# Two reloads issued by ScalarE, and the transposes of the next x behind the aggregate's low parts

**Trace summary.** How to read it: one execution, slowest core, us unless ns; L and a number is a source line. 1 busy time by engine, 2 the same in 40 slices (tenths; PEclk the granted TensorE clock), 3 DMA queues, 4 the chain that set the end, 5 groups by cost and what they waited for, 6 DMA issues and landing times.

```text
span 1165.5 us, 14016 instructions
## 1 busy us (share of the span) xinstructions
PE 1137.3 (98%) x5145; PEld 944.7 (81%) x5145; DVE 775.4 (67%) x1025; ACT 505.5 (43%) x808; POOL 71.9 (6%) x101
## 2 busy tenths in 40 slices
PE   9979999999999999999999999999999999999995
PEld 8858888888877888888887888888887888888884
DVE  6776657658768575575777755755777747556576
ACT  6544444444443444444444444444444444444432
POOL 1000000000303000000031100000011300000003
PEclk9989999999999999999999999999999999999997
DMA  9526326325665353251654732514456645144142
GB/s 296 183 57 188 109 73 181 99 82 139 207 195 184 109 181 99 82 172 58 206 185 139 253 97 84 170 61 131 122 167 183 224 135 179 63 120 115 68 143 73
DMA packets 95115, 163.43 MB, mean 140 GB/s; under 512 B 9542, under 2 KB 27472, under 8 KB 95056
## 3 DMA queue, kind: packets, MB, share of 16 engines
q1 hardware_dynamic: 92992, 155.23, 43.2%
q0 software_dynamic: 2064, 7.35, 1.7%
HBM read 117.45 MB, written 12.58 MB: 112 GB/s over the span
## 4 chain that ended last, share of the span: by engine, by line
PE 88%; DVE 3%; DMA 3%; POOL 2%; ACT 1%; issue 1%; SPq 1%; ACTq 0%; DVEq 0%; POOLq 0%
PE slot L484 43%; PE slot L494 33%; PE slot L650 9%; DMA out_dram<-x_res 3%; PE slot L518 2%; POOL x_res L461 2%; DVE x_res L950 1%; DVE node_tiles L929 1%; DMA h_nodes<-in_adj_dram 1%; POOL rstd L452 1%; SPq L367 1%; DVE agg L929 0%; ACT node_tiles L702 0%; PE slot L534 0%; ACT adj_ops L702 0%
## 5 line engine op out<-in xcount | busy, mean ns | idle before, releaser
L494 PE MATMUL slot<-adj_ops,node_tiles 128*128 128x512 f32 x1380 | 320.5, 389 | 1.8 <-ACT rbuf L791 1.8
L494 PEld LDWEIGHTS slot<-adj_ops,node_tiles 128*128 128x128 f32 x1380 | 258.9, 188 | 56.3 <-issue 2.6
L929 DVE TENSOR_TENSOR agg<-rbuf,agg 128x512 fp32r<-128x512 f32 x92 | 59.4, 687 | 133.0 <-ACT agg L702 133.0
L484 PE MATMUL slot<-agg,dzT_hi 128*128 128x512 f32 x384 | 127.6, 393 | 8.0 <-ACT rbuf L770 8.0
L494 PE MATMUL slot<-adj_sums,node_tiles 128*128 128x512 f32 x552 | 128.9, 389 | 0.0
L484 PE MATMUL slot<-agg,w4T_hi 128*128 128x512 f32 x384 | 126.3, 390 | 2.1 <-DVE agg L929 2.1
L484 PE MATMUL slot<-node_tiles,u3T_hi 128*128 128x512 f32 x384 | 126.0, 389 | 0.0
L484 PE MATMUL slot<-agg,w5T_hi 128*128 128x512 f32 x384 | 126.0, 389 | 0.0
L494 PEld LDWEIGHTS slot<-adj_sums,node_tiles 128*128 128x128 f32 x552 | 103.6, 188 | 21.5
L650 PE MATMUL slot<-agg,u5T_hi 128*128 128x512 f32 x368 | 117.0, 389 | 0.0
L1179 DVE TENSOR_TENSOR rbuf<-rbuf,hT 128x1024 f32<-128x1024 f32 x48 | 58.7, 1224 | 75.3 <-ACT rbuf L770 74.9
(11 more groups left out here) (116 smaller groups left out, 1605.6 us busy)
## 6 DMA issues: line engine op xcount, KB each, us to landing
adj_ops<-saved_A SPq DMA_DIRECT2D x45, 2048.0 KB, 9.6
h_nodes<-rbuf SPq DMA_DIRECT2D x368, 64.0 KB, 5.6
x_in<-in_x_dram SPq DMA_DIRECT2D x7, 1024.0 KB, 10.8
hT<-x_res SPq DMA_DIRECT2D x112, 64.0 KB, 2.0
x_res<-in_x_dram SPq DMA_DIRECT2D x7, 1024.0 KB, 5.7
out_dram<-x_res POOLq DMA_DIRECT2D x7, 1024.0 KB, 10.1
saved_A<-adj_ops SPq DMA_DIRECT2D x2, 2048.0 KB, 14.7
weight_rows<-in_L_gnn_w_w_dram SPq DMA_DIRECT2D x3, 512.0 KB, 12.2
```

The lines of the kernel that those rows point to most:

```text
L484: last = nc.tensor.matmul(ps[:, a, :], s, m, start=opens and n == 0, stop=closes and n == len(todo) - 1, skip_group_check=continues)
L494: last = nc.tensor.matmul(ps, node[:, low, cols], mov[:, k, :], start=not adds and k == n == 0, stop=k == KC - 1 and n == 2, skip_group_ch ...
L929: return nc.vector.tensor_tensor(dst, src, hi.bitcast(F32), ALU.subtract)
```

**Old kernel.**

- time, median of 3 runs: 1167.67 us (1167.55 to 1167.79)
- the profiled execution, its time: 1167.32 us
- its span: 1165.5 us
- TensorE busy: 1137.3 us (98%)
- VectorE busy: 775.4 us (67%)
- ScalarE busy: 505.5 us (43%)
- GpSimd busy: 71.9 us (6%)
- granted TensorE clock, mean: 0.992
- DMA `adj_ops<-saved_A`, 45 issues of 2048 KB, median to landing: 9.6 us

**Reference program.**

```python
h = x                                     # adj stands for in_mat and for out_mat
for _ in range(3):
    a_in = einsum('nm,bmd->bnd', adj, h)
    av = concatenate([a_in, a_in], axis=-1)
    z = sigmoid(_lin(av, w3_w, w3_b) + _lin(h, u3_w, u3_b))
    r = sigmoid(_lin(av, w4_w, w4_b) + _lin(h, u3_w, u3_b))
    hv = tanh(_lin(av, w5_w, w5_b) + _lin(r * h, u5_w, u5_b))
    h = (1.0 - z) * h + z * hv
return _layernorm(x + h)
```

**Modification.** The issue of both reloads moves from SyncE's program to ScalarE's: A22 ahead of ScalarE's first copy of a turn, A11 behind its wait for the last block product. VectorE's transposes of the next x's blocks move from ahead of the sum C12 to behind the last low part of the aggregate.

```diff
--- before.py
+++ after.py
@@ -388,11 +388,6 @@
                 i = pos % 2
                 final, fresh, prepare = kind(pos, first, last)
                 n = 2 * p - 1 if pos == 0 else 2 * p
-                if not first:
-
-                    sp.wait_ge(s_A22, DMA)
-                    sp.wait_ge(s_P[1], g)
-                    sp.dma_start(whole_home(STREAM), saved[1]).then_inc(s_A22, DMA)
                 if last and pos == 1:
 
                     sp.wait_ge(s_op_lo["B22"], g)
@@ -411,10 +406,6 @@
                 if final and prepare:
                     sp.wait_ge(s_prep, EXCHANGE * (g + 2))
                     load_x_res(n)
-                if prepare and not first:
-
-                    sp.wait_ge(s_P[4], g)
-                    sp.dma_start(whole_home(STREAM), saved[0]).then_inc(s_A11, DMA)
                 if pos == 1 and not last:
                     sp.wait_ge(s_op_lo["B22"], g)
                     load_x_in(2 * p + 2)
@@ -853,7 +844,9 @@
 
                 def half():
 
+                    act.wait_ge(s_A22, DMA)
                     act.wait_ge(s_P[1], g)
+                    act.dma_start(whole_home(STREAM), saved[1]).then_inc(s_A22, DMA)
                     act.wait_ge(s_op_lo["T1"], g)
                     act.wait_ge(s_T["T2"], g)
                     copy(held_1, X).then_inc(s_held1, 1)
@@ -884,6 +877,8 @@
                     act.wait_ge(s_C12, g)
                     C_hi(0, 1, Y)
                     act.wait_ge(s_P[4], g)
+                    if prepare:
+                        act.dma_start(whole_home(STREAM), saved[0]).then_inc(s_A11, DMA)
                     C_hi(1, 0, X)
 
                 if first:
@@ -1137,8 +1132,6 @@
                     dve.wait_ge(s_P[7], g)
                     dve.wait_ge(s_held5, g)
                     add(held_5, X, held_5).then_inc(s_C22, 1)
-                    if fresh and prepare:
-                        blocks_of_next_x()
                     dve.wait_ge(s_P[3], g)
                     dve.wait_ge(s_held2, g)
                     add(Y, held_2, Y).then_inc(s_C12, 1)
@@ -1146,6 +1139,8 @@
                     C_lo(1, 1, held_5)
                     C_lo(0, 1, Y)
                     C_lo(1, 0, X)
+                    if fresh and prepare:
+                        blocks_of_next_x()
 
                 def sums_of_nodes():
```

**Predicted.** TensorE was taken to set the pace. V from r*h opening 3.9 and 2.7 us later, three turns each, 0.8 us gains already swallowed, gave 11.7 + 8.1 = 19.8 us, taken as 19: 1186.7 us, range 1178 to 1192.

**Outcome.** New time over old: 1.0238, so slower.

The changed kernel takes 1192.79 us (median of 4 runs, 1192.35 to 1202.55) against 1167.61 us (1166.54 to 1167.79) for the kernel before. It is 25 us slower: the ratio of the medians is 1.0216. The ratio over all runs is 1.0238, 95% interval 1.0185 to 1.0290; it is higher because it takes in the run of 1202.55 us, which stands apart from the other three (they lie within 1 us). No other reading here uses that run. The profiled execution has a span of 1190.6 us, 25.1 more than before.

The account below looks back on a forecast made before the run.

Parts of the forecast that it names:

- moving the reloads frees nothing and costs only an issue of 0.6 us: No TensorE wait there ends on a DMA; ScalarE pays an issue of about 0.6 us ahead of its last high part.
- the three waits for the aggregate's low parts: In position-0 turns, low parts queue behind the next x's transposes, which wait for x_res; the change removes them, 2 us at most.
- the late transposes delay the residual: Transposes start 6.4 us (position 5) and 3.6 us (position 0) later; the residual, 19.85 us behind, moves to about 305.7 and 351.8.
- the forecast's own start of 286.0 us: Position 5: transposes follow the low part of C(1,0), which needs the last block product, ending at 284.19; start near 286.0.
- TensorE's opening of V from r*h for chunk 1: Possible at 312.6 and 358.7 instead of 308.7 and 356.0: 3.9 and 2.7 us later, in three turns of each.
- 19 us, not 19.8: Total loss taken as 19 us, since the reload of x_res no longer has A11's 2 MB right behind it.
- the sum of one path: Delay from transposes through residual to V from r*h: 11.7 us in position 5 plus 8.1 in position 0, 19.8 us.
- The strongest way to the other side: Exchange and x_res reload run quicker without A11 on SyncE's queue, only the three waits go: 1165.6 us; faster by over 0.2%: 0.06.

**Why the prediction was right in its direction and wrong in its size.**

**The main cause.** The kernel became 25 us slower (1192.79 against 1167.61 us) because the residual comes late in the six turns whose next turn begins a new x. One buffer, x_res, first holds the next x's transposed blocks until 16 small DMAs have exchanged them, and is then reloaded with the x to be added as the residual. VectorE has the low parts of r*h, which TensorE needs for its last product of the turn (V from r*h), behind that residual. In a position 5 the residual moved from 299.25 to 305.90 us, 6.0 us later once the 0.67 us by which that turn began later are taken off; in the next position 0 (348.25 and 356.66, in turns that begin at 311.39 and 315.75) 4.0 us. TensorE then waited 18.0 us in all for those low parts, where it had waited none. Both halves of the change do this, each alone: with the transposes moved alone the kernel took 1184.42 us, 16.2 more than the kernel before on the same chip, with the reloads moved alone 1192.68 us, 24.5 more. With the reloads alone a good part of the loss is one stage further, in waits of the next turn for the aggregate's low parts (8.0 us, against 7.6 at V from r*h). That the residual's place is the link was shown by putting it behind the low parts of r*h in the changed kernel: all those waits went and the kernel took 1179.58 us. 13.2 us came back and not all 25, as in its new place the residual held up the next turn's fifth block product (10.7 us of gaps).

**The step that failed: that moving the reloads frees nothing and costs only an issue of 0.6 us.** The issue is indeed 0.53 us. But the step looked only at who waits for the reloads, and not at what else the DMA engines carry when they start. Before, the 2 MB of A11 were issued by SyncE behind the exchange and behind the reload of x_res (at 293.93 us, the block products having ended at 284.19). Issued by ScalarE as soon as the block products are over, with the transposes left early, they run beside the exchange: a 64 KB piece landed in 6.2 us in place of 2.0, and the lag from transposes to residual was 24.35 us in place of 19.85. With that half alone the kernel lost 24.5 us; with A11 issued some 11 us later from the same queue it lost 8.2, and with A22 alone moved 6.0.

In the full change this half adds 8.4 us to what the late transposes cost alone (1192.79 against 1184.42 us; 7.5 us by the starts of the matmuls). In each of the six turns the transposes start 0.57 us later than with the transposes moved alone, since ScalarE's issue stands ahead of the last high part, and the lag from them to the residual is 19.5 us in the mean in place of 18.8. TensorE opens V from r*h 1.2 us later by both. To this come 1.3 us of the last block product waiting for A22, which lands later from ScalarE's queue (median 12.3 us against 10.2 before), and 2.4 us more of late matmuls behind the longer waits, nearly all at half clock.

**That the three waits for the aggregate's low parts go, 2 us at most: right.** They were 2.1 us and are gone.

**That the late transposes delay the residual: right as a mechanism; its size fits the full change and not the transposes alone.** Forecast were transposes 6.4 and 3.6 us later (by the forecast's own start of 286.0 us it is 6.6, and the same order in the turn that begins at 311.39 gives 3.8); measured were 6.6 (286.71 less 279.40 and 0.67) and 3.9 (336.64 less 328.40 and 4.36). The lag from transposes to residual was taken as 19.85 us and was 19.2 and 20.0. TensorE's opening of V from r*h for chunk 1 was forecast 3.9 and 2.7 us later; by the starts of the matmuls it came 3.6 and 3.3 us later in the first two of these turns. With the transposes moved alone it came only 2.5 and 1.8 us later in the mean, as the lag was 18.8 us and no issue stood ahead of ScalarE's last high part. So the term for this path was too large for the path alone, and in the full change what the moved reloads added filled it up: part of the good fit is luck.

**That 19 us, not 19.8, should be taken, as the reload of x_res no longer has A11 behind it: not borne out.** The reload landed in 6.0 us by the median, against 5.7 before.

**Why the sum was nevertheless near.** The two delays do not add: 16.2 and 24.5 us each alone, 25.2 together. In the first position 5 of the changed kernel A11 is issued at 284.89 and takes 9.9 us, and the exchange follows late:

```profile
284.89 0.53 ACTq L881 DMA_DIRECT2D adj_ops<-saved_A  x1
```

```profile
288.03 10.03 SPq L367 DMA_DIRECT2D hT<-x_res  x16
299.63 0.39 SPq L350 DMA_DIRECT2D x_res<-in_x_dram  x1
```

Its last pieces, on which the reload of x_res waits, land when A11 is over (1.6 us from the last issue to the reload, as before). So the late transposes hide most of the collision that the early reloads would have caused, and remove the wait for the low parts of the aggregate that it would have caused too. The prediction had the sum of one path and took it for the whole; 6 us were missing, and its upper bound of 1192 was passed by 0.8.

**Where the missing 6 us are.** The position 5 turns lost 11.3 us (49.93, 50.44 and 49.67 against 46.24 each) where 11.7 had been forecast. The position 0 turns lost 11.9 (52.63, 51.92 and 51.03 against 48.33, 48.11 and 47.27) where 8.1 had been: chunk 1's V opened 3.3, 3.7 and 3.8 us later and not 2.7, and 1.0 us is the first matmul behind the loop's jump back. The rest is outside those six, above all the 1.3 us of A22. A term that was not in the sum at all is the clock: behind three of the new waits TensorE was granted 1.2 GHz for a while, and the matmuls there came some 4 us late in all. Its net cost is smaller: in the position 5 with such a stretch the turn took 50.44 us, in those without it 49.93 and 49.67, for the slow matmuls of chunk 0 fill time in which chunk 1 would have waited.

**The strongest way to the other side** (without A11 on SyncE's queue the exchange and the reload run so much quicker that the residual stays hidden, 1165.6 us) did not happen: the exchange's pieces landed in 3.3 us by the median in that position 5, against 2.0 before, and the reload was no quicker.

What stays open: the first matmul behind the loop's jump back comes 0.7 to 1.1 us late where TensorE has not waited for chunk 1's low parts shortly before it, and 1.6 to 2.0 us where it has. With the statistics alone moved behind the low parts it comes without any such gap. The profile puts the gap down to ScalarE's tanh. Its cause was not tested, and it makes 0.9 us of the 25.

**What to carry to other kernels.**

A large prefetch that nothing waits for is not free to start earlier: ask which small, awaited transfers it will run beside, and read their time to landing, not only its own. In this kernel the order of the issues on SyncE's queue had worked as a priority for the small pieces, and issuing the large load earlier from another queue took it away; issued later from that other queue, the load left them alone. When two parts of a change delay the same link, their costs are not to be added, and a total that comes out near the forecast does not show that the forecast's path was the only one: run each part alone.

**What the runs showed of the hardware that was not expected.**

- The 64 KB exchange DMAs of the next x from SyncE's queue landed in 2.0 us with no 2 MB load beside them and in 6.2 us beside one from ScalarE's queue. With A22 alone moved to ScalarE's queue its 2 MB landed in 12.2 us by the median, beside the exchange of h; from SyncE's queue, issued at the same moment of the turn, in 10.2 us.
- Waits of 2.3 us in a TensorE that was otherwise fully busy were followed in some turns by a stretch at 1.2 GHz and in others not: the first position 5 of the changed kernel waited 2.30 us and kept 2.4 GHz, the second waited 2.29 us and did not. With the residual behind the low parts of r*h, the wait ahead of the fifth block product was 1.84 us in each position 0: two of the three were followed by such a stretch, one was not.
